# A graph layer with routed experts on one core: halves of a dense adjacency in passes, jobs loaded two ahead, other cohort sizes

## The diff under test

The plan: B1 takes 7 tiles and 3.2 of dense work (6 and 3.6 before), so 751 tiles are gathered ahead of the main stage (702 before); the cohorts are 14, 14, 12, 6, 3 (14, 12, 10, 8, 5), again 133 jobs; the first job's tick is step 77 (90 before), the last step with a gathered tile 139 (175), and 108 of the 135 ticks lie in the 200 steps with heads (99).

```diff
-DOH_RING = 8
-DOH_BATCH = 4
-MULT_CHUNK = 7
+DOH_RING = 10
+BUILD_LEAD = 2
-B1_TILES, B2_TILES = 6, 8
-B1_DENSE, B2_DENSE = 3.6, 6.9
-BUILD_COST, HI_COST, FINISH_COST = 0.46, 0.23, 0.6
+B1_TILES, B2_TILES = 7, 8
+B1_DENSE, B2_DENSE = 3.2, 6.9
+BUILD_COST, HI_COST, FINISH_COST = 0.23, 0.22, 0.6
-W_BUFS, T_BUFS = 5, 4
+W_BUFS, T_BUFS, AHEAD = 5, 4, 2
+FINALS = 3
-COHORTS = (14, 12, 10, 8, 5)
+COHORTS = (14, 14, 12, 6, 3)
```

```diff
 def dense_pieces():
-    for s in range(SETS):
-        for g in range(SET_GROUPS):
-            pieces.append((BUILD_COST, Build(s, g)))
-            if g == 2 and s:
-                pieces.append((FINISH_COST, Finish(s - 1)))
-        for h in range(0, BLOCKS, MULT_CHUNK):
-            pieces.append((HI_COST * MULT_CHUNK, Mult(s, range(h, h + MULT_CHUNK))))
+    for n in range(2 * SETS + 1):
+        builds = [Build(n // 2, n % 2, g) for g in range(SET_GROUPS)] if n < 2 * SETS else []
+        mults = [Mult((n - 1) // 2, (n - 1) % 2, c) for c in chunks_of((n - 1) % 2)] if n else []
+        for k in range(SET_GROUPS + BUILD_LEAD):
+            if k < len(builds):
+                pieces.append((BUILD_COST, builds[k]))
+            if k >= BUILD_LEAD and mults:
+                pieces.append((HI_COST * len(mults[k - BUILD_LEAD].chunk), mults[k - BUILD_LEAD]))
+            if k == 5 and n % 2 and n > 1:
+                pieces.append((FINISH_COST, Finish((n - 3) // 2)))
...
 # VectorE: one call for each half of a group, 5 ahead of TensorE
-                compare(lo_onehot3[:, place:place + DOH_BATCH, :], iota16[:, :], lo_pairs3[:, t:t + DOH_BATCH, :], P)
-                compare(key_onehot3[:, place:place + DOH_BATCH, :], iota_key[:, :],
-                        rel_pairs[:, t:t + DOH_BATCH, :], KEY_COLS).then_inc(dense_onehots, 1)
+                wait(dve, half_built, q - DOH_RING // GROUP_TILES + 1)
+                compare(lo_onehot3[:, place:place + GROUP_TILES, :], iota16[:, :], lo_pairs3[:, t:t + GROUP_TILES, :],
+                        P)
+                compare(key_onehot3[:, place:place + GROUP_TILES, 0:cols],
+                        iota_key[:, HALF_KEYS[half].start:HALF_KEYS[half].start + cols],
+                        rel_pairs[:, t:t + GROUP_TILES, :], cols).then_inc(dense_onehots, 1)
```

```diff
-            for e in range(EXPERTS):
-                for n, w in enumerate((w1, w2)):
...
+                if 2 <= b < 2 + 2 * EXPERTS:
+                    pack_expert((b - 2) // 2, b % 2, (w1, w2)[b % 2])
...
 # TensorE, a unit of B1
                 sum_tiles(u.tiles)
-                if u.block:
-                    turn_q(u.block - 1)
                 keys_values(u.block)
                 selves_queries(u.block)
                 dense(u.after)
+                if u.block:
+                    turn_q(u.block - 1)
                 turn_zones(u.tiles)
 # ScalarE, a unit of B1
-                dense(u.before)
+                dense(u.before[:len(u.before) // 2])
+                if b:
+                    exp_q(b - 1)
+                dense(u.before[len(u.before) // 2:])
                 copy_zones(u.tiles)
-                if b:
-                    copy_qt(b - 1)
...
                 dense(u.after)
-                exp_q(b)
+                if b:
+                    copy_qt(b - 1)
 # VectorE: split_projection(b - 1) opens unit b (it closed unit b - 1)
```

```diff
+        each = 6 if final else 2
         for i in range(2 * n):
-            scatters[k + (i // 8 if final else i)].append((FIRST_OF[g] + i // 2, i % 2))
+            scatters[k + i // each].append((FIRST_OF[g] + i // 2, i % 2))
...
-            free += 2
+            free += 1
...
             for st in STEPS:
+                for n in st.ticks:
+                    if n == 0:
+                        for first in range(AHEAD):
+                            load_job(first)
+                    if n + AHEAD < JOBS:
+                        load_job(n + AHEAD)
                 for b in late:
                     store_out(b)
                 late = st.finals
-                for n in st.stores:
-                    store_answer(n)
-                for n in st.ticks:
-                    if n == 0:
-                        load_job(0)
-                    if n + 1 < JOBS:
-                        load_job(n + 1)
...
+            def store_answer(n):
+                g = max(c for c in range(len(COHORTS)) if JOB_FIRST[c] <= n)
+                row = (n - JOB_FIRST[g]) * P
+                act.wait_ge(y_copied, n + 1)
+                act.dma_start(answers[g][row:row + P, :], y_out[n % 2]).then_inc(y_stored[n % 2], 16)
```

More of the change, by code:

```diff
@@ L79 @@
 LAG = 2
-assert BLOCKS == CHUNK * CHUNKS and DENSE_TILES % DOH_BATCH == 0 and DENSE_TILES % DOH_RING == 0
+assert BLOCKS == CHUNK * CHUNKS
 C_EYE = P
@@ L116 @@
 Unit = namedtuple("Unit", "kind block tiles before after")
-Build = namedtuple("Build", "set group")
-Mult = namedtuple("Mult", "set chunk")
+Build = namedtuple("Build", "set half group")
+Mult = namedtuple("Mult", "set half chunk")
 Finish = namedtuple("Finish", "set")
@@ L139, in zone_ends, with chunks_of @@
     return [j // ZONE_TILES for j in tiles if j % ZONE_TILES == ZONE_TILES - 1 or j == GATHER_TILES - 1]
+def chunks_of(half):
+    his = HALF_HI[half]
+    ends = [his.start + len(his) * (n + 1) // SET_GROUPS for n in range(SET_GROUPS)]
+    return [range(a, b) for a, b in zip([his.start] + ends, ends)]
 def dense_pieces():
     pieces = []
-    for s in range(SETS):
-        for g in range(SET_GROUPS):
-            pieces.append((BUILD_COST, Build(s, g)))
-            if g == 2 and s:
-                pieces.append((FINISH_COST, Finish(s - 1)))
-        for h in range(0, BLOCKS, MULT_CHUNK):
-            pieces.append((HI_COST * MULT_CHUNK, Mult(s, range(h, h + MULT_CHUNK))))
+    for n in range(2 * SETS + 1):
[8 more added lines that the diff above has]
+                pieces.append((FINISH_COST, Finish((n - 3) // 2)))
     return pieces + [(FINISH_COST, Finish(SETS - 1))]
@@ L247, in use_order @@
     for u in B1_UNITS:
-        order += [("xn", u.block), *dense_uses(u.before)]
+        order += [("xn", u.block), *dense_uses(u.before), *dense_uses(u.after)]
         order += [("qt", u.block - 1)] if u.block else []
-        order += dense_uses(u.after) + [("zone", z) for z in zone_ends(u.tiles)]
+        order += [("zone", z) for z in zone_ends(u.tiles)]
     order += [("qt", BLOCKS - 1), "k_col", "k_row"]
@@ L268 @@
 USE = {name: n for n, name in enumerate(use_order())}
-HALF_OF = {(s, g, h): (s * SET_GROUPS + g) * 2 + h for s in range(SETS) for g in range(SET_GROUPS) for h in (0, 1)}
 def scattered_by(p):
@@ L549, in gps_kernel @@
         deg_inverted = sem("deg_inverted")
-        b2_landed = [sem(f"b2_landed{n}") for n in range(T_BUFS)]
         prepare_chain, finish_chain = sem("prepare_chain"), sem("finish_chain")
@@ L706, in load_job @@
                 sp.dma_start(sent_in[n % T_BUFS], sent[g][row:row + P, :]).then_inc(sent_landed[n % T_BUFS], 16)
-            def store_answer(n):
-                sp.wait_ge(y_copied, n + 1)
-                g = max(c for c in range(len(COHORTS)) if JOB_FIRST[c] <= n)
-                row = (n - JOB_FIRST[g]) * P
-                sp.dma_start(answers[g][row:row + P, :], y_out[n % 2]).then_inc(y_stored[n % 2], 16)
             def store_base(p):
@@ L753, in _ @@
                 store_out(b)
-            for n in (0, 1):
-                sp.wait_ge(out_stored[n], 16 * ((BLOCKS + 1 - n) // 2))
+            for n in range(FINALS):
+                sp.wait_ge(out_stored[n], 16 * len(range(n, BLOCKS, FINALS)))
         @block.gpsimd
@@ L888, in dense @@
                     if isinstance(p, Build):
[L889 removed]
+                        build_half(p)
                     elif isinstance(p, Mult):
[L891 removed]
+                        multiply(p)
                     else:
                         place_set(p.set)
[L895 to L906 removed]
@@ L908, in multiply, with build_half @@
-            def multiply(s, chunk):
-                first_half = chunk.stop <= HALF_HI[0].stop
-                pe.wait_ge(half_evicted, (s + 1) * SET_GROUPS * 2 - first_half)
-                wait(pe, set_copied, s)
-                for h in chunk:
+            def build_half(p):
+                q = (p.set * 2 + p.half) * SET_GROUPS + p.group
+                pe.wait_ge(dense_onehots, q + 1)
+                wait(pe, half_evicted, q - BUILD_BUFS + 1)
+                keys = HALF_KEYS[p.half].stop - HALF_KEYS[p.half].start
+                for n in range(GROUP_TILES):
+                    place = (q * GROUP_TILES + n) % DOH_RING
+                    mm = pe.matmul(build[q % BUILD_BUFS][:, 0:keys], lo_onehot3[:, place, :],
+                                   key_onehot3[:, place, 0:keys], start=n == 0, stop=n == GROUP_TILES - 1,
+                                   skip_group_check=True)
+                mm.then_inc(half_built, 1)
@@ L913, in multiply @@
+            def multiply(p):
```

(8 more changed lines are left out.)

127 lines of the change are left out of this document (59 added, 68 removed).

## What the kernel has to compute

```python
xn = _layernorm(x)
# graph part
neigh_sum = segment_sum(xn[src], dst, N)              # 200000 rows of 256 gathered and added
neigh_mean = neigh_sum / max(deg, 1)
g = relu(concat([xn, neigh_mean]) @ W + b); g = g / max(norm(g), 1e-12)
# attention part
q, k, v = split(xn @ Wqkv); q = softmax(q, per head) * SCALE; k = softmax(k, over nodes)
out = (q @ (k^T v)) @ Wout; mix = layernorm_gamma(out)
x = x + g + mix
# experts: 8, two for each token
t = _layernorm(x)
rw, re = top_k(softmax(t @ router_w.T), 2); rw = rw / sum(rw)
for e in range(8):
    y_e = gelu(t @ w1[e] + b1[e]) @ w2[e] + b2[e]
x = x + t + sum over the two chosen experts of rw * y_e
```

## Baseline

| | us |
|---|---|
| median of 3 runs | 2246.07 (2241.81 to 2254.47) |
| the profiled execution's own time | 2239.25 |
| its span, first to last instruction | 2237.5 |

### One profiled run, no edit

One profiled execution on the slowest core, in us unless ns is written; L12 is line 12 of the kernel. 1 busy time (PEld: TensorE's weight loads), 2 busy tenths in 40 slices (PEclk: granted clock), 3 DMA queues, 4 the chain that ended last, 5 costly groups with the idle time before them and its releaser, 6 DMA issues.

```text
span 2237.5 us, 31285 instructions
## 1 busy us (share of the span) xinstructions
PE 1689.0 (75%) x10026; PEld 1265.1 (57%) x10026; DVE 969.8 (43%) x2909; ACT 616.7 (28%) x1669; POOL 1173.8 (52%) x1154
## 2 busy tenths in 40 slices
PE   2068888888888998999875676558888878776773
PEld 2045555555557777777752555446666656555552
DVE  8334444544544454444421788735243543321101
ACT  5223333333332333333310000022222222222221
POOL 1435455545654777777777765743534641413112
PEclk9999999999999999999985766678878788787877
DMA  6935455555543434444443454466767876766664
GB/s 218 209 106 163 158 158 161 176 158 170 165 139 109 124 115 121 118 121 120 115 148 108 146 158 132 150 208 220 243 208 239 259 235 202 228 199 206 209 195 148
DMA packets 226534, 378.50 MB, mean 169 GB/s; under 512 B 34107, under 2 KB 153320, under 8 KB 226376
## 3 DMA queue, kind: packets, MB, share of 16 engines
q1 hardware_dynamic: 171512, 226.61, 32.3%
q0 software_dynamic: 54864, 149.89, 23.1%
HBM read 283.72 MB, written 96.85 MB: 170 GB/s over the span
## 4 chain that ended last, share of the span: by engine, by line
PE 51%; DVE 14%; DMA 11%; SPq 6%; POOL 6%; ACT 5%; issue 5%; DVEq 0%; POOLq 0%; ACTq 0%
DMA sb_stage<-sent_tokens 9%; PE ps_zone L913 7%; PE ps_zone L915 7%; PE ps_hidden L1108 5%; POOL sb_ring L789 5%; PE ps_expert L1118 5%; PE ps_proj L977 4%; PE ps_hidden L984 4%; DVE sb_key_onehot L1519 4%; PE ps_zone L869 3%; PE ps_zone L871 3%; PE ps_expert L1122 3%; PE ps_expert L903 2%; ACT sb_adjacency L1213 2%; PE ps_hidden L1097 2%
## 5 line engine op out<-in xcount | busy, mean ns | idle before, releaser
L789 POOL DMA_INDIRECT sb_ring<-xn_table,sb_idx x947 | 970.6, 1025 | 669.4 <-PE ps_zone L871 347.4
L913 PE MATMUL ps_zone<-sb_arena,sb_adjacency 128*121 128x256 f16 x1372 | 313.5, 274 | 4.9 <-ACT sb_adjacency L1213 4.8
L915 PE MATMUL ps_zone<-sb_arena,sb_adjacency 128*121 128x257 f16 x1372 | 312.7, 274 | 0.0
L869 PE MATMUL ps_zone<-sb_ring,sb_onehot 128*128 128x256 f16 x947 | 260.3, 303 | 54.4 <-DMA sb_ring<-xn_table,sb_idx 33.9
L871 PE MATMUL ps_zone<-sb_ring,sb_onehot 128*128 128x257 f16 x947 | 261.9, 305 | 0.0
L837 POOL DMA_INDIRECT sb_stage<-answers,sb_arena x98 | 94.0, 959 | 282.7 <-DVE sb_arena L1860 167.6
L1097 PE MATMUL ps_hidden<-sb_consts,sb_stage 128*128 128x128 f32 x266 | 69.2, 351 | 186.4 <-DMA sb_stage<-sent_tokens 186.2
L1519 DVE TENSOR_TENSOR sb_lo_onehot<-sb_iota,sb_lo_pairs 128x512 f16<-128x512 f16 x154 | 65.5, 425 | 303.4 <-PE ps_expert L903 170.6
L1519 DVE TENSOR_TENSOR sb_key_onehot<-sb_iota_key,sb_rel 128x2160 f16<-128x2160 f16 x154 | 196.6, 1276 | 0.0
L913 PEld LDWEIGHTS ps_zone<-sb_arena,sb_adjacency 128*121 128x121 f16 x1372 | 185.3, 135 | 18.4 <-ACT sb_adjacency L1213 11.9
L915 PEld LDWEIGHTS ps_zone<-sb_arena,sb_adjacency 128*121 128x121 f16 x1372 | 185.7, 135 | 7.9 <-issue 7.9
(11 more groups left out here) (214 smaller groups left out, 2877.4 us busy)
## 6 DMA issues: line engine op xcount, KB each, us to landing
sb_adjacency<-expert_pack SPq DMA_DIRECT2D x54, 513.0 KB, 4.1
sb_key_onehot<-expert_pack SPq DMA_DIRECT2D x53, 513.0 KB, 4.2
sb_stage<-sent_tokens SPq DMA_DIRECT2D x133, 128.0 KB, 3.9
answers<-sb_stage SPq DMA_DIRECT2D x133, 128.0 KB
sent_tokens<-sb_zeros SPq DMA_DIRECT2D x42, 384.0 KB, 4.5
sb_ring<-xn_table,sb_idx POOLq DMA_INDIRECT x947, 3.0
sb_w_kv<-expert_pack SPq DMA_DIRECT2D x26, 513.0 KB, 4.2
keys_values<-sb_stage SPq DMA_DIRECT2D x49, 256.0 KB, 2.3
```

What stands on the lines that cost most here:

```text
L789: pool.indirect_dma_start(ring3[:, place, 0:2 * D], None, table, bass.IndirectOffsetOnAxis(tile_idx, 0)).then_inc(signal, 16)
L869: pe.matmul(zone_bank[:, 0:D], oh, rows[:, 0:D], start=first, stop=False, skip_group_check=True)
L913: pe.matmul(set_sum[0:SET_ROWS, 0:D], adj3[:, h, :], rows16[:, h, 0:D], start=h == 0, stop=False, skip_group_check=True)
L915: mm = pe.matmul(set_sum[0:SET_ROWS, 0:D + 1], adj3[:, h, :], rows16[:, h, D:2 * D + 1], start=False, stop=h == BLOCKS - 1, skip_group_che ...
```

## Measured

New time over old: 0.898, so faster.

The changed kernel takes 2020.99 us (median of 4 runs, 2005.99 to 2028.77) where the kernel before, run beside it, takes 2249.15 (4 runs, 2241.81 to 2254.47): a ratio of 0.898 with a 95% interval of 0.8914 to 0.9045. The prediction was 2005, with a range of 1910 to 2090. The profiled run, the fastest of the four, took 2005.99 us, with a span of 2004.2; before it was 2239 and 2237.5.

A forecast was written before the change was run, and what follows sets the result against it. No engine was full throughout: GpSimd bounds B2, SyncE's order paces the jobs. Terms 42 + 30 + 16 + 23 + 115 + 13 = 239 off the profiled 2239 us give 2000, some 2005 with 7 added; range 1910 to 2090.

The forecast's parts named there:

- Copies out of the head: Head: without the copies into expert_pack, unit 0's keys start near 86 us instead of 128.37; -42 us.
- B1: B1's 48 units: 45 us of TensorE waits go, 15 are added, its work hardly moves; -30 us.
- The two waits named: B1: TensorE's waits for the query's softmax (13.2 us) and for ScalarE's copies of the halves (16.0) go.
- the added one: B1: TensorE waits until ScalarE has copied the turned query; 15 us taken, bounds from nothing to 48 times 1.2.
- Compares and B2: B2: shorter compares by halves cut each gather's wait from 0.13 to 0.08 us over 328 gathers; -16 us.
- First tick: Before the first job: two scatters a step leave some 20 gathers between 28 scatters, 61 us instead of 84; -23 us.
- Jobs: Stage with jobs: loads two ahead and stores on ScalarE take it from 735 to 620 us; -115 us.
- The third rival: Jobs: lead not used, SyncE blocked at store_out for a block VectorE finishes late; 77 us of waits return, 2082; chance 0.05.
- End: After the jobs: three blocks at once, some 18 us from 2206 to the end instead of 31.5; -13 us.
- ScalarE held by its stores: Jobs: stores meeting full queues hold ScalarE, a tick becomes 7.8 us, the whole 2420; chance 0.04 for the slower side.
- the transfers staying where they are: Jobs: a share of 0.69 is near what mixed transfers give, so jobs take 690 us, kernel 2075; chance 0.17.
- TensorE as the pace: All waits go, jobs take 560 us and B1 gives 60, so the kernel takes 1915; chance 0.14.

The follow-up runs named there:

- run 7: Kernel before with only the 17 copies into the packed weights moved from the head into B1, one a unit: 2196.86 us (0.9812).
- run 9: Changed kernel with four final buffers, four scatters a step instead of two, and the query's turn ahead of the dense work: 1926.92 us (0.857).
- run 8: Kernel before with only the compare of 2160 columns issued as four of 540: 2255.17 us (1.0052).
- run 1: Changed kernel loading only w1 of each job's weights, 256 of 513 KB a job: 1975.34 us (0.8752).
- run 3: Changed kernel with jobs asked for one ahead instead of two: 2037.15 us (0.9047).
- run 4: Changed kernel with answers stored by SyncE again, behind the load of the job two ahead: 2062.61 us (0.9149).
- run 5: Changed kernel with four final buffers instead of three: 1935.33 us (0.8628).
- run 6: Changed kernel with four final buffers and only w1 of each job's weights loaded: 1901.87 us (0.848).
- run 10: Changed kernel with four final buffers and jobs asked for one ahead instead of two: 1954.02 us (0.8695).
- run 11: Changed kernel with four final buffers and answers stored by SyncE again: 1997.37 us (0.8891).
- run 2: Kernel before loading only w1 of each job's weights: 2200.06 us (0.9763).
- run 12: Changed kernel with four final buffers, the query's turn early, two scatters a step, first jobs of two cohorts six steps later: 1879.3 us (0.8344).

## Review

### Why the prediction was right, and where it was not

*Copies out of the head* (-42, measured -43.7): right, with the cover it named; run 7 shows it alone. In B1 a copy costs SyncE 0.59 us (median), where the head's 16 took 2.5 each.

*B1* (-30, measured -54.1): the waits were near, and a term is missing. The two waits named are gone and the added one cost 27.9 us, not 15, within its bounds; all of TensorE's waits went from about 76 to 54 us, which is 23 of the 54. The other 30 are TensorE's busy time:

```profile
128.00:677.00 549.00, 471.49 (x2698) 316.84 (x2696) 252.02 (x592) 194.83 (x499) 291.88 (x288) 0.94 0.50 157
```

```profile
84.50:579.00 494.50, 441.35 (x2675) 307.51 (x2674) 286.21 (x910) 187.50 (x479) 348.86 (x352) 1.00 0.71 200
```

The prediction said that the work hardly moves, and that is right: 36 of the 1372 pairs of product matmuls and 42 of the build matmuls went from B1 into B2 with the plan's new costs, and 47 pairs for gathered tiles came. What moved is the granted clock, from 0.94 to 1.00, and the sum has no term for it. By the trace's record of the clock TensorE is busy for 55 us of B1 at the lower of its two levels before, and for none after. Matmuls of 256 columns follow each other there by 0.21 us instead of 0.11, so at the upper level these 55 us would be some 28: nearly all of the 30. Each of the 14 falls of the clock in B1 before comes with a wait of TensorE of 1.3 to 3.4 us beside it; after the change the longest wait is 0.8 us and there is no fall, and in run 9 the one fall comes right behind a wait of 3.3. That the waits are the cause is argued from this; no run changes the one without the other.

*Compares and B2* (-16, measured -8.7): the mechanism is right and the conclusion not shown. The excess of a gather fell from 0.13 to 0.09 us (0.08 predicted), and run 8 shows that a gather pays for the length of the running compare. But time taken from the gathers does not come out of B2 one for one, as the step had it: run 8 took 0.08 us from every gather and B2 got 2 us shorter. There was a sign of it in the earlier trace rows: beside the one wait at the start, some 10 of the 31.2 us are short waits of GpSimd for TensorE, so GpSimd was nearly full without setting the pace alone. TensorE's wait for the long compares, 17.7 us in B2, is gone in the changed kernel, its wait for gathers went from 33.3 to 52.1, and all its waits add up to 77 us in both. Whether B2 gained at all stays open: the same stretch takes 544.9 to 561.2 us in the eight profiled kernels that share this B2 (the change and runs 1, 3 to 6, 10 and 11), and 553.4 to 554.1 in the four with B2's plan of before (the kernel before and runs 2, 7 and 8).

*First tick* (-23, measured -26.2): right, by the count of gathers between the scatters (38 before, 18 after; 20 were predicted). What the step left out shows in run 9: the number of scatters a step also moves the jobs in the plan.

*Jobs* (-115, measured -94.0): the size is near by luck, the reason fails. The step that failed is what is late next: the transfers themselves, at a share of 0.82. The share came to 0.79, but runs 1 and 5 show that this was not a limit: with the same bytes it went to 0.95 in a stretch of 107 us. What took the place of SyncE's 300 us of waits for copies was SyncE again, held in `load_base` for its own store into the same buffer. The third rival had SyncE held at a finished block and priced it at 77 us; it stood in the next line, for a transfer and not for VectorE, and a fourth buffer gives 75 us of the stage back. Before, blocks were finished two steps apart and this wait was 2.1 us in all; the change finishes one in every step, and with three buffers the load in a step takes the buffer whose store went out just ahead of it. The prediction costed the third buffer as no added instruction and did not follow which store each load waits for.

So the waits, the only thing that the step priced, gave less than half of it: all of TensorE's waits in the stage fell by 43 us (158 to 115), those for rows behind the first from 155 to 107. The other 51 us are again TensorE's busy time, 573 to 522 for the same 2800 matmuls, at a granted clock of 0.86 instead of 0.81:

```profile
1471.00:2203.00 732.00, 572.93 (x2800) 433.86 (x2800) 238.52 (x930) 198.28 (x577) 252.60 (x259) 0.81 0.69 221
```

By the clock's record 241 us of the busy time were at the lower level before and 142 after; at 0.21 for 0.11 us that is worth 50. The step carried the busy time over as it was. Why the clock rises is not shown: from the change to run 5 the waits fall by 36 us and the busy time by 40, but from the kernel before to run 2 by 40 and by 5.

Nor did the prediction split the edit: the stores on ScalarE carry most of it (42 and 62 us when undone, 54 and 57 in the stage), the lead of two little (16 and 19, 13 in the stage). The other cohorts and the finals in every step were not run apart.

*End* (-13, measured -6.7): the 18 us from the last answer's store on were right (1985.82 to 2004.2). The term set them against 31.5 us that began at 2206, 2.9 us behind the last job's rows (2203.1). Between those rows and the store the changed kernel takes 9.2 us, so 6 were left out.

Of the rivals, ScalarE held by its stores is excluded by the 326 ns of each, and the transfers staying where they are by run 5. TensorE as the pace did not come with the change (busy 522 of 638 us); run 12 is nearer to it (478 of 540).

### What to carry to other kernels

Where a queue issues a store and behind it a load into the same buffer, every round pays the store's flight, and everything queued behind pays too: count the buffers so that the load waits for the store of an earlier round, and follow for each load by name which store it waits for. A DMA share that is alike in all stretches is no sign of a limit as long as the queue that issues the transfers is seen waiting. An engine that is nearly full by busy time and issue need not set the pace: look at whether its own waits point back to another engine, since time taken from it can then go into them. A sum of waits carries the busy time over as it was: look at the granted clock behind it, which gave some 28 us in B1 and 50 with the jobs here.

### What the runs showed of the hardware that was not expected

- The cost of a compare to GpSimd's gathers goes by its length, and not by the time spent comparing alone. In some 460 us of B2 a gather takes 1088 ns beside compares of 1.27 and 0.43 us (VectorE compares for 156 us), 1010 when each long one is cut in four (169 us, run 8), and 1046 beside compares of 0.43 and 0.29 us (277 us, the change).
- TensorE did the same matmuls of the stage with jobs (2798 to 2800) in 573, 522 and 482 us of busy time at granted clocks of 0.81, 0.86 and 0.92 (before, the change, run 5). In these three kernels time taken from its waits came back once more in its busy time; in runs 2 and 12 it hardly did.
- The DMA share falls less than the bytes: half of the weights took 22% of the stage's bytes (35 of 162 MB), and the rate went from 253 to 212 GB/s, but the share only from 0.79 to 0.71.
